# New orders of steps on all five engines of a decoder layer, and the context's tiles on 128 partitions with zero rows

## The edit

All five orders are new, and the buffers of the context and of its two weights have 128 partitions instead of 64: rows 64 to 127 are set to zero once, by VectorE, so that the two matmuls that read them (steps `project.k` and `project.v`) contract over 128 rows. The steps themselves are otherwise the same.

```diff
--- before.py
+++ after.py
@@ -29,38 +29,39 @@
 BELOW = -1e-30
 
 SP_ORDER = [
-    "-2:start.kv0 2:parts_in -2:row0_in -5:start.row0 -6:load_x -2:start.later -2:spread 8:store 3:shift_in",
-    "-1:load_ctx 1:parts_out",
+    "-16:start.row0 -8:load_x 2:shift_in -4:row0_in -4:spread 0:parts_out -7:start.kv0 0:parts_in -3:load_ctx",
+    "-30:start.later 6:store",
 ]
 PE_ORDER = [
-    "5:up.0 4:pv.self3 2:early.1 3:attend.0 2:late.1 -34:start.c 3:attend.1 4:tail.self0 -43:start.u 3:attend.2",
-    "0:ctxt 5:up.1 2:late.2 3:attend.3 2:early.2 3:attend.4 0:out 4:tail.cross 3:attend.5 -4:r0.probs_t 2:late.3",
-    "3:attend.6 2:early.3 3:attend.7 -4:r0.mix -3:start.bp 4:tail.self1 -75:start.q0 3:attend.8 2:late.4",
-    "3:attend.9 2:early.4 3:pv.self0 -4:r0.mix_t 3:attend.10 3:attend.11 1:project.v 4:tail.y 2:late.5 2:early.5",
-    "3:attend.12 4:tail.proj 3:attend.13 5:up.2 -3:kv 2:early.6 3:attend.14 2:late.6 3:attend.15 -68:start.kv0",
-    "3:pv.self1 0:x1t -6:r0.scores 3:attend.16 2:early.7 3:pv.cross0 3:attend.17 2:late.7 0:project.q -3:q 5:down",
-    "3:attend.18 3:attend.19 0:project.k 2:shift_t -4:r0.ctx 3:pv.self2 4:x2t 1:early.0 1:late.0 3:pv.cross1",
+    "1:project.q 5:up.0 4:attend.17 4:attend.18 4:pv.self2 -4:r0.mix 1:project.k 3:shift_t 4:attend.19",
+    "-4:r0.mix_t 2:early.0 -6:start.bp 4:pv.self3 -72:start.q0 -6:r0.scores -35:start.u 1:project.v 2:late.0",
+    "2:early.1 4:pv.cross1 5:up.1 4:tail.self0 3:attend.0 2:early.2 -4:r0.ctx 3:attend.1 2:late.1 4:tail.cross",
+    "3:attend.2 -3:q 3:attend.3 3:attend.4 4:tail.self1 2:early.3 3:attend.5 2:late.2 5:up.2 -1:ctxt 4:tail.y",
+    "2:early.4 3:attend.6 3:attend.7 2:late.3 4:tail.proj -30:start.c 3:attend.8 -1:out 2:early.5 3:attend.9",
+    "-5:r0.probs_t 3:pv.self0 3:attend.10 2:late.4 3:attend.11 3:pv.cross0 0:x1t 2:early.6 3:attend.12",
+    "3:attend.13 2:late.5 -4:kv 5:down 2:late.6 3:attend.14 3:pv.self1 4:x2t 3:attend.15 2:early.7 -62:start.kv0",
+    "3:attend.16 2:late.7",
 ]
 ACT_ORDER = [
-    "1:project.hi 4:pv.cross1 5:tanh.0 4:pv.self3 3:attend.0 1:project.mid 3:attend.1 3:attend.2 0:ctxt",
-    "3:attend.3 -59:start.kv0 3:attend.4 3:attend.5 -66:start.q0 -4:r0.probs_t 3:attend.6 3:attend.7 5:tanh.1",
-    "3:attend.8 -4:r0.mix 3:attend.9 -30:start.c 6:norm3 3:pv.self0 3:attend.10 4:tail.y 3:attend.11 -4:r0.mix_t",
-    "1:project.v 3:attend.12 3:attend.13 0:norm1 5:tanh.2 -5:r0.exp 3:attend.14 -3:kv 3:pv.self1 3:attend.15",
-    "0:x1t 3:attend.16 3:attend.17 4:norm2 0:project.q -3:q -2:exp 3:pv.cross0 3:attend.18 3:attend.19",
-    "0:project.k 3:pv.self2 -43:start.u 4:x2t",
+    "4:pv.self2 -4:r0.mix 1:project.k 4:attend.19 1:project.hi 4:pv.self3 -4:r0.mix_t 4:pv.cross1 1:project.mid",
+    "5:tanh.1 -2:exp 3:attend.0 3:attend.1 1:project.v 3:attend.2 3:attend.3 -3:q 3:attend.4 3:attend.5 5:tanh.2",
+    "-1:ctxt 4:tail.y 3:attend.6 3:attend.7 -5:r0.exp 6:norm3 3:attend.8 0:norm1 3:attend.9 3:pv.self0",
+    "3:attend.10 -5:r0.probs_t 3:attend.11 0:x1t 3:attend.12 3:pv.cross0 3:attend.13 4:norm2 -34:start.u",
+    "3:attend.14 -4:kv 4:x2t 3:attend.15 3:pv.self1 -24:start.c 3:attend.16 0:project.q -51:start.kv0 3:attend.17",
+    "3:attend.18 -83:start.q0 4:tanh.0",
 ]
 DVE_ORDER = [
-    "-1:total 2:early.0 2:late.0 5:ga.0 -1:none 0:ctxn 5:hid.0 -1:den 2:late.1 2:early.1 4:tail.self0 2:late.2",
-    "-4:r0.rec -1:inverse 2:early.2 0:res1 4:tail.cross 2:late.3 2:early.3 4:tail.self1 -56:start.q0 2:late.4",
-    "2:early.4 5:ga.1 0:moments1 5:hid.1 2:late.5 2:early.5 4:res2 -2:score.0 4:moments2 2:early.6 5:ga.2",
-    "2:late.6 5:hid.2 -2:score.1 2:early.7 2:late.7 -2:top -6:r0.scores 2:join -2:below 2:shift_hi",
-    "1:start.weights -1:mix.0 -6:r0.gate -5:start.bp 2:shift_lo -2:gate -6:r0.max 5:res3 2:shift_t -14:start.bv",
-    "-1:mix.1 -4:r0.ctx 5:moments3",
+    "5:hid.0 2:late.0 2:early.1 -1:ctxn -2:below 4:tail.self0 -5:r0.max 5:ga.1 -16:start.bv 2:early.2 -4:r0.ctx",
+    "4:tail.cross 5:hid.1 2:late.1 -2:gate 4:tail.self1 2:early.3 -2:total 2:late.2 -6:r0.gate -2:none 5:ga.2",
+    "2:early.4 5:hid.2 4:res2 2:late.3 4:moments2 2:early.5 -1:res1 2:late.4 -1:moments1 -2:den 2:early.6",
+    "0:start.weights 2:late.5 -2:mix.0 5:res3 2:late.6 -2:mix.1 5:moments3 2:early.7 -10:start.bp 2:late.7",
+    "-5:r0.rec 2:join 2:shift_hi -2:inverse 2:shift_lo -44:start.q0 -3:score.0 2:shift_t -3:score.1 1:early.0",
+    "4:ga.0 -7:r0.scores -3:top",
 ]
 POOL_ORDER = [
-    "3:mask.13 3:mask.14 3:mask.15 -3:products.0 0:rest 2:mask.0 0:lo 2:mask.1 2:mask.2 2:mask.3 -2:mixes.0",
-    "5:rstd.3 2:mask.4 2:mask.5 3:tail.y -2:mixes.1 -1:rstd.1 2:mask.6 2:mask.7 2:mask.8 -3:products.1 2:mask.9",
-    "3:rstd.2 2:mask.10 2:mask.11 2:mask.12",
+    "3:mask.5 -2:mixes.1 4:rstd.2 3:mask.6 3:mask.7 3:mask.8 -3:products.0 3:mask.9 3:mask.10 3:mask.11",
+    "-3:products.1 3:mask.12 3:mask.13 3:mask.14 3:mask.15 -1:rstd.1 0:rest 0:lo 2:mask.0 5:rstd.3 2:mask.1",
+    "3:tail.y 2:mask.2 2:mask.3 2:mask.4 -3:mixes.0",
 ]
 
 PV_UNITS = ["self0", "cross0", "self1", "self2", "self3", "cross1"]
@@ -115,7 +116,7 @@
     QC = 2 * S
     COLS = QC + S + SC
     BIAS = 5 * E
-    PADS = 12
+    PADS = 15
 
     parts_dram = nc.dram_tensor("parts_dram", [P, TERMS, COLS], bf16).ap()
     kv0_dram = nc.dram_tensor("kv0_dram", [B, 2 * E], f32).ap()
@@ -145,8 +146,8 @@
         w1_sb = sb("w1_sb", [P, 4, E])
         w2_sb = sb("w2_sb", [P, 5, E])
         wk_rows_sb = sb("wk_rows_sb", [P, E])
-        wck_sb = sb("wck_sb", [CC, E])
-        wcv_sb = sb("wcv_sb", [CC, E])
+        wck_sb = sb("wck_sb", [P, E])
+        wcv_sb = sb("wcv_sb", [P, E])
         wgu_sb = sb("wgu_sb", [P, 2 * HID])
         wd_sb = sb("wd_sb", [P, 3, E])
         cols = sb("cols", [P, 9])
@@ -164,7 +165,7 @@
 
         x_sb = sb("x_sb", [P, XBUF, NT, E])
         xt_sb = sb("xt_sb", [P, XBUF, S])
-        ctxt_sb = sb("ctxt_sb", [CC, CBUF, 2 * SC])
+        ctxt_sb = sb("ctxt_sb", [P, CBUF, 2 * SC])
         kv_win = sb("kv_win", [P, KVBUF, SLOTS, 2 * E])
         q_sb = sb("q_sb", [P, NT, E])
         prod = sb("prod", [P, NT, CAND, H, D + 1])
@@ -336,8 +337,8 @@
             def load_later(k):
                 sp.dma_start(const16[:, :], k_bf16).then_inc(weights_loaded, 16)
                 sp.dma_start(w2_sb[:, :, :], w2).then_inc(weights_loaded, 16)
-                sp.dma_start(wck_sb[:, :], wck).then_inc(weights_loaded, 16)
-                sp.dma_start(wcv_sb[:, :], wcv).then_inc(weights_loaded, 16)
+                sp.dma_start(wck_sb[0:CC, :], wck).then_inc(weights_loaded, 16)
+                sp.dma_start(wcv_sb[0:CC, :], wcv).then_inc(weights_loaded, 16)
                 sp.dma_start(wgu_int, wgu).then_inc(weights_loaded, 16)
                 sp.dma_start(wd_int.rearrange("p (c e) -> p c e", c=3), wd).then_inc(weights_loaded, 16)
                 sp.dma_start(k_st[ROWS:KROWS, :, :, :, :].rearrange("r b p v t -> r (b p) (v t)"),
@@ -352,7 +353,7 @@
             def load_ctx(k):
                 if k >= CBUF:
                     sp.wait_ge(p_filled, got("project.v", k - CBUF))
-                sp.dma_start(ctxt_sb[:, k % CBUF, :], ctxt[k, :, :]).then_inc(ctx_loaded[k % CBUF], 16)
+                sp.dma_start(ctxt_sb[0:CC, k % CBUF, :], ctxt[k, :, :]).then_inc(ctx_loaded[k % CBUF], 16)
 
             def spread(k):
                 sp.wait_ge(l_emptied, got("kv", k))
@@ -891,6 +892,9 @@
             V = nc.vector
             V.memset(kv_win[0:32, :, 2:4, :], 0.0).then_inc(pads_set, 1)
             V.memset(kv_win[96:P, :, 6:8, :], 0.0).then_inc(pads_set, 1)
+            V.memset(wck_sb[CC:P, :], 0.0).then_inc(pads_set, 1)
+            V.memset(wcv_sb[CC:P, :], 0.0).then_inc(pads_set, 1)
+            V.memset(ctxt_sb[CC:P, :, :], 0.0).then_inc(pads_set, 1)
             V.memset(ones16[:, :], 1.0).then_inc(pads_set, 1)
             V.memset(ones[:, :], 1.0).then_inc(pads_set, 1)
             V.memset(none_slot(lsc), BELOW).then_inc(pads_set, 1)
```

## What the kernel has to compute

```python
def local_attn(x):                      # wq, wk, wv, wo with biases
    scores = einsum(q, k) / sqrt(8)
    mask = (abs(i - j) <= 2) | (i == 0) | (j == 0)
    scores = where(mask, scores, -1e9) + pos_bias(i - j)
    scores = where(scores < 0, -1e9, scores)
    return (softmax(scores) @ v) @ wo.T + bo

def cross_attn(x, ctx):
    y  = softmax(causal(q @ k.T / sqrt(8))) @ v          # k, v from x
    y += softmax(qc @ kc.T / sqrt(8)) @ vc               # kc, vc = ctx @ Wck, ctx @ Wcv
    return y @ Wp + bp

def ffn(x):
    return (silu(x @ wg.T) * (x @ wu.T)) @ wd.T          # hidden 384

x = layernorm(x + local_attn(x))
x = layernorm(x + cross_attn(x, ctx_512))
x = layernorm(x + ffn(x))
```

## Baseline

| | before |
|---|---|
| time, median of 3 runs | 565.6 us (561.99 to 566.64) |
| the profiled execution | 564.98 us, span 563.2 us |
| TensorE (PE) busy | 479.5 us (85%), 4149 matmuls |
| VectorE (DVE) busy | 411.5 us (73%) |
| ScalarE (ACT) busy | 347.7 us (62%) |
| GpSimd (POOL) busy | 342.3 us (61%) |
| mean granted TensorE clock | 0.943 |

### One profiled run, no edit

One profiled execution on the slowest core, in us unless ns is written; L12 is line 12 of the kernel. 1 busy time (PEld: TensorE's weight loads), 2 busy tenths in 40 slices (PEclk: granted clock), 3 DMA queues, 4 the chain that ended last, 5 costly groups with the idle time before them and its releaser, 6 DMA issues.

```text
span 563.2 us, 12110 instructions
## 1 busy us (share of the span) xinstructions
PE 479.5 (85%) x4149; PEld 340.0 (60%) x4149; DVE 411.5 (73%) x1010; ACT 347.7 (62%) x873; POOL 342.3 (61%) x566
## 2 busy tenths in 40 slices
PE   1465465949999999999999999999999999899853
PEld 0243333627676777777766777676767777475542
DVE  7145546746989888889888888898998877584332
ACT  1021322337786778777867787777878787477611
POOL 4045572538687677877596869686968546254320
PEclk9999966768999999999999999999999999899986
DMA  5432247748493938393928383856539273700000
GB/s 146 121 114 77 78 125 135 151 112 175 116 206 101 185 98 168 98 175 98 180 92 157 100 159 104 151 129 126 137 63 192 76 122 95 111 2 22 6 5 19
DMA packets 86404, 63.72 MB, mean 113 GB/s; under 512 B 20344, under 2 KB 81768, under 8 KB 86344
## 3 DMA queue, kind: packets, MB, share of 16 engines
q1 hardware_dynamic: 86344, 62.96, 50.1%
HBM read 31.53 MB, written 22.56 MB: 96 GB/s over the span
## 4 chain that ended last, share of the span: by engine, by line
PE 57%; DMA 10%; POOL 9%; SPq 8%; issue 6%; DVE 5%; ACT 4%; ACTq 0%; POOLq 0%; DVEq 0%
DMA kv_win<-kv_win 5%; PE bank_v L625 4%; PE bank_s L606 4%; PE bank_t L681 4%; PE bank_t L689 3%; PE bank_m L571 3%; PE bank_t L682 3%; PE bank_v L636 2%; POOL prod L1200 2%; PE bank_v L643 2%; DMA parts_dram<-parts 2%; PE bank_m L583 2%; POOL prod L1190 2%; PE bank_l L439 2%; PE bank_s L612 2%
## 5 line engine op out<-in xcount | busy, mean ns | idle before, releaser
L1225 POOL TENSOR_SCALAR_AFFINE_SELECT p_self<-p_self 128x256 f32<-128x256 f32 x256 | 98.7, 407 | 78.7 <-ACT p_self L826 78.5
L826 ACT ACTIVATE p_self<-bank_s 128x384 f32<-128x384 f32 x256 | 120.9, 490 | 36.9 <-PE bank_s L607 35.9
L1075 DVE TENSOR_REDUCE rmax<-bank_m 128x2 f32<-128x512 f32 x128 | 88.0, 687 | 26.3 <-PE bank_m L572 26.0
L1190 POOL TENSOR_TENSOR prod<-kv_win,q_sb 128x768 f32<-128x768 f32 x32 | 58.1, 1816 | 80.1 <-DMA kv_win<-kv_win 54.6
L1082 DVE TENSOR_REDUCE rmax<-bank_m 128x8 f32<-128x512 f32 x128 | 86.9, 679 | 16.7 <-PE bank_m L586 15.7
L606 PE MATMUL bank_s<-q_st,k_st 100*128 100x256 bf16 x256 | 69.3, 279 | 3.8 <-ACT p_self L826 3.4
L1200 POOL TENSOR_TENSOR prod<-kv_win,lgated 128x896 f32<-128x896 f32 x32 | 60.4, 1895 | 0.0
L607 PE MATMUL bank_s<-q_st,k_st 100*128 100x128 bf16 x256 | 55.3, 220 | 0.0
L571 PE MATMUL bank_m<-k_st,q_st 96*128 96x512 bf16 x128 | 51.1, 399 | 2.2 <-DVE rmax L1075 1.9
L715 ACT ACTIVATE y_t<-bank_v 128x256 f32<-128x256 f32 x96 | 36.7, 382 | 22.8 <-PE bank_v L629 16.7
L958 DVE TENSOR_REDUCE lsc<-prod 128x96 f32<-128x864 f32 x32 | 33.4, 1045 | 19.5 <-POOL prod L1190 19.5
(11 more groups left out here) (184 smaller groups left out, 1206.4 us busy)
## 6 DMA issues: line engine op xcount, KB each, us to landing
q_st<-parts_dram SPq DMA_DIRECT2D x32, 384.0 KB, 6.5
kv_win<-kv_win SPq DMA_DIRECT2D x32, 224.0 KB, 5.2
parts_dram<-parts SPq DMA_DIRECT2D x16, 384.0 KB, 2.6
k_st<-parts_dram SPq DMA_DIRECT2D x32, 192.0 KB, 4.9
kv_win<-kv_dram SPq DMA_DIRECT2D x16, 256.0 KB, 7.2
parts_dram<-parts SPq DMA_DIRECT2D x16, 256.0 KB, 2.9
parts_dram<-parts SPq DMA_DIRECT2D x16, 240.0 KB, 2.9
parts_dram<-parts SPq DMA_DIRECT2D x16, 160.0 KB, 2.7
```

What stands on the lines that cost most here:

```text
L826: A(p_self[:, (4 * g + r) % RING, :], bank_s[u % 2][:, 0:3 * P], ACT.Exp, scale=SCALE).then_inc(s_emptied[u % 2], 1)
L1075: V.tensor_reduce(rmax[:, :, pair, 1], bank_m[0][:, :].rearrange("p (v k) -> p v k", v=2), X, ALU.max).then_inc(m_emptied[0], 1)
L1190: TT(prod[:, t, :, :, 0:D], keys.rearrange("p c (h d) -> p c h d", d=D), q_sb[:, t, :].rearrange("p (h d) -> p h d", d=D).unsqueeze(1).bro ...
L1225: nc.gpsimd.affine_select(out=diag, in_=diag, compare_op=ALU.is_ge, fill=0.0, base=0, pattern=[[0, 2], [1, P]], channel_multiplier=-1).the ...
```

## Expected

The prediction took TensorE to bound the middle and one batch's chain of local attention, projection and transfers the front. It summed 565.6 - 6 - 5 + 10 - 3 to about 561, shaded to 560 us, from 545 to 576.

## Timing with the edit

Change in run time: -4.3%.

The changed kernel takes 539.85 us (median of 4 runs, 536.66 to 541.14) against 565.36 us before (4 runs): a ratio of 0.9573 with a 95% interval of 0.952 to 0.9627, or 24 us less. The profiled execution took 540.02 us, with a span of 538.3 us (before: 564.98 and 563.2).

What follows compares the result with a forecast made beforehand.

Steps and rivals of the forecast that it cites:

- The keys' longer lead costs 10 us in the fill: Fill: a sixth batch's keys now precede the first early scores; half of one 19.6 us turn exposed, +10 us.
- New orders can gain little in the steady stretch: Middle of the kernel: TensorE busy 98.73 of 100 us, so removing waits gains little; only less TensorE work counts.
- The lead saves about 3 us later: After the fill: the keys' lead saves about 3 us of TensorE work and idle time, set against the +10 us.
- The zero rows: Context's key and value matmuls: 128 rows save 0.34 to 0.45 us in each of 16 batches, 5 to 7 us.
- The weights loaded first save 5 us: Front: late weights loaded first, so most of the 6.30 us of issue wait goes, about -5 us.
- The far side: Whole extra turn exposed, TensorE waiting 2% of the steady stretch: about 580 us; chance 0.25 for slower by over 1%.

## Review

### Why the prediction was wrong

The prediction was 560 us, from 545 to 576; the kernel takes 539.85 us. Its direction was right and two of its steps failed, both to the same side.

**Main cause.** Two gains of about equal size. In the fill, the local keys of the first batches are computed and spread before the first scores, so that GpSimd no longer stands waiting for them: with the keys of only two batches put later again in the changed kernel, the first output projection came at 160.1 us instead of 148.0 (159.2 before the change), and the kernel took 552.8 us instead of 539.9. In the turns behind the fill TensorE sets the pace. In four turns with the same number of matmuls it took 27.51 us per batch before the change, 26.73 with the new orders alone and 26.14 with the zero rows as well. With the new orders alone the whole kernel took 547.5 us, with the zero rows alone 559.8.

**"The keys' longer lead costs 10 us in the fill" failed.** I took a turn of the keys from the old trace, 19.6 us, and charged half of it for one turn more. But a turn of the fill is no fixed price: it was long because the keys came late. In the old order the sixth batch's keys stood behind the first early scores (106.2 us), their spread behind the stacks' transfers, and GpSimd waited 13.2 us for it with the projection's rest and the row masks behind it in the same order. In the new one these keys are computed at 80.6 us, the first early scores start 1.5 us later than before (92.2 against 90.8 us), and the output projection 11.2 us earlier. The term had the wrong sign: with the new orders as they are, the early keys of two batches were worth 12.1 us in the fill. The old trace had the row for it: GpSimd's 26.3 us of waits for the spread between 78 and 160 us. I read TensorE's waits in the fill, and not what the engine behind them waited for.

**"New orders can gain little in the steady stretch" failed.** The view by engine said that TensorE was 98.7% busy; I took that for no room and busy time for work. With the new orders alone, a turn in the four turns just named fell by 0.78 us: 0.47 us were waits that went, and 0.31 us shorter distances from start to start between the same number of matmuls. A matmul's neighbour is part of its price here: the 128-row matmul ahead of a 64-row one took 0.31 us, ahead of a 128-row one 0.23. Which of the moved neighbours carry the 0.31 us a turn was not isolated by a run. Over the eleven turns from the first batch's output projection to the twelfth's the orders alone gave 6.6 us (294.0 to 287.4), for which the forecast had nothing but the 3 us that the keys' lead saves.

**"The lead saves about 3 us later" was about right.** The keys a turn further ahead moved the local keys and queries of one batch out of these turns and into the fill, about 2.1 us of TensorE work (0.26 us a turn over eight turns).

**The zero rows: the mechanism held, the size per batch was low.** I summed 0.34 to 0.45 us per batch, for the two context matmuls alone. Under the same orders, with and without the rows, it was 0.58 us: 0.41 for the two matmuls (0.37 to 0.16 and 0.42 to 0.22), and 0.17 for the 128-row matmul just ahead of each. The term of 5 to 7 us was 9 us by the two ratios to the kernel before (0.9736 without the rows, 0.9573 with them), give or take some 5 us, and 6.2 us between the two profiled executions, so that in the whole time it is not clearly off. The Trainium skill says of this, in TensorEngine Tiling (Array Packing), Key Properties: "Changing tiling mode (not just tile) drains the TensorE", and lists 64 rows as a mode of its own under Available Configurations; the trace agrees, as the matmul ahead of a 64-row one took 0.31 instead of 0.23 us.

With the old orders the same rows gave only 4 us and 0.37 us a turn: there TensorE's waits grew from 0.30 to 0.43 us a turn. In the turns the two parts of the change help each other; in the whole time that is not clear of the noise.

**"The weights loaded first save 5 us" was too large.** The first keys start at 22.5 us instead of 24.9: 2.3 us. The 6.3 us of waiting for the late weights went, but 4.4 us of waiting for row 0's bias, now loaded behind them, came into TensorE's list of waits.

**Two slips that the result doesn't hang on.** The first attention step came at 120.1 us in the old trace, as TensorE's first score matmul of it, and not at 125.35, which is a later exponential on ScalarE. And the terms add up to 561.6 us, not quite "about 561".

**The far side did not occur.** The other side of the forecast, the new orders leaving TensorE waiting for 2% of the steady stretch, would have been real with the queue's order a little different: with the spreads put behind the stacks' transfers in the new orders, the kernel took 622.6 us, TensorE waiting 25.0 us of 200 for masks that stood behind GpSimd's wait for the spread.

### What to carry to other kernels

Where a fill is long, don't price a turn of it from the old trace: look at which in-order engine stands waiting there, for which transfer, and what else stands behind that wait in its order. Before comparing a turn of two pipelines with different leads, count the matmuls in both stretches. On a TensorE that is near 100% busy, busy time still holds the price of switching between shapes; compare start-to-start times of the same matmul beside different neighbours, and pad a lone 64-row matmul between 128-row ones with zero rows. A part of a change that takes work off the pacing engine is worth its full size only when no other engine becomes the one waited for.

### What the runs showed of the hardware

With five transfers per batch issued by ScalarE in the kernel before, ScalarE lost 3.7 us a batch in its own order (26.2 us in seven waits, 0.56 to 0.87 us for each issue), TensorE waited for its next copy in every turn, and the kernel took 613.1 us against 562.2. The Trainium skill, in Trainium Kernel Development and Optimization, Key Constraints, says that issuing from several engines at once only saves the sequencer's issue time; here that time was moved to an engine whose next copy TensorE waits for.

In the fill the granted clock changed too. Between the shift steps of the first two batches, busy time by engine before and after (columns: stretch, its length, PE, PEld, DVE, ACT, POOL busy with their instructions, clock, DMA share, GB/s):

```profile
113.60:144.10 30.50, 23.57 (x185) 15.98 (x185) 18.14 (x39) 16.11 (x41) 17.54 (x25) 0.78 0.67 157
```

```profile
112.00:133.10 21.10, 19.20 (x186) 13.07 (x185) 19.20 (x41) 16.43 (x42) 16.50 (x21) 1.00 0.69 145
```

About as many matmuls took 23.57 us at a mean clock of 0.78, partly at 1.2 GHz, and 19.20 us at 2.4 GHz throughout; TensorE stood idle 6.9 us of the first stretch and 1.9 us of the second. Before the change it was busy 5.43 us from 110 to 120 us and granted half the clock from 120 to 130; after it, it was busy 7.62 us from 110 to 120 and kept the full clock until the end of its stretch. So of the 9.4 us between the two stretches, 5.0 are less idle time and 4.4 less busy time. That the 4.4 are the clock's is argued and not shown: the two stretches don't hold quite the same matmuls, and no run changed the clock alone. The changed kernel had slow stretches as well, half the clock from 90 to 100 us and 0.83 from 130 to 140.
